# A decoder layer on one core: first loads in order of need, an early exponential table, and a centring placed ahead of its wait

## The chip, the cores and the metric

The kernel runs on one core of one Trainium2 chip. The metric is the device time of one execution in microseconds; lower is better. Times are medians of several runs; the profile is of one further execution.

## The reference

One post-norm decoder layer for 8 batches of 112 rows with 256 features, all in 32-bit floating point. LN is the mean and variance normalisation without gain.

```
x = LN(x + W4(softmax((xW1+b1)(xW2+b2)^T / 16) (xW3+b3)) + b4)              # first attention, one head
c = LNg(x + co(softmax(q(x) k(ctx)^T / 4 + mask) v(ctx)))                   # cross attention, 16 heads, 375 context rows
s = LNg(c + so(softmax(q(c) k(c)^T / 4) v(c)))                              # self attention, 16 heads
f = LNg(s + fo(gelu(fi(s))))                                                # feed-forward, 1024 wide
x = LN(x + f)
e = argmax(x . centroids)                                                   # one of 8 experts for each row
y = x + relu((LN(x) * gamma_e + beta_e) W1_e + b1_e) W2_e + b2_e
x = LN(alpha * y + (1 - alpha) * x),  alpha = sigmoid(x . centroid_e)
```

## The kernel before

The work is cut into steps of a batch (`aqk`, `as`, `at`, `av`, `ay` are the queries and keys, scores, transposed probabilities, values and output of the first attention; `ck`, `cv`, `cq`, `qk`, `cm`, `ct`, `pv` belong to the cross attention; `sqk`, `sv`, `sm`, `st` to the self attention; `f1` and `f2` to the feed-forward part). One string, `ORDER` (L62 to L77), lists the steps of all batches in one order, and each of TensorE, VectorE, ScalarE and GpSimd walks through that list (`STEPS`) and issues its own part of each step. Semaphores tie the engines together. TensorE's products for the steps go into two PSUM banks in turn (`bank_out`, `out_slot`), so a step on TensorE waits until VectorE has read the step two before it. Transposes and scores use further banks.

Some steps that the change and the prediction touch:

- `aw` forms the product of W3 and W4 on TensorE (L559) and VectorE copies it over W3 (L895); the later `av` use it.
- `ay`, `cy`, `sy`, `f2` end a sublayer. VectorE adds the residual (L936 or L939), takes mean and variance (`take_stats`, L862 and L865), GpSimd forms the reciprocal deviation (L1355, L1358).
- `ab`, `cb`, `sb`, `zb` normalise on VectorE (L946). For the feed-forward part `zf` does it in two linked instructions: L1003 subtracts the mean and multiplies by the gain `fog`, L1007 multiplies by the reciprocal deviation and adds the attention's input `x1`. Both stand behind the wait for GpSimd.
- `ax`, `cx`, `sx`, `zx` are transposes on TensorE (L496), copied out by VectorE (L955, L965). `sc` and `rk` choose the expert for each row and count places in its tile (L699, L707, L708; VectorE L1023 to L1060); `al` scatters the rows to their experts' slots (GpSimd L1407); `zn` takes statistics for the expert's normalisation.
- `ei`, `en` and `first` begin the first expert's tile while the last batch is still being chosen for; it is loaded by L432, normalised by L1071 and multiplied at L504. Behind the list come the tiles of the experts.

The order of the loads is SyncE's (L386 to L411) and, in the beginning, ScalarE's (L1222 to L1225). TensorE warms up at the start with six 128 by 128 products of the identity (L530). It does so again behind four steps near the end of the list, by a table of counts (L60):

```
WARM = {("sc", 6): 8, ("rk", 6): 6, ("zx", 7): 6, ("ei", 0): 4}
```

A 32-bit product appears in the profile as two matmul records, so six products are 12 records.

Of the kernel before, what the change touches and what calls it, by code (L numbers as in the profile page):

```python
# [8 lines left out]
ALU = mybir.AluOpType  # L9
# [3 lines left out]
B, S, D, KX = 8, 112, 256, 375  # L13
# [46 lines left out]
WARM = {("sc", 6): 8, ("rk", 6): 6, ("zx", 7): 6, ("ei", 0): 4}  # L60
# [77 lines left out]
def decoder_layer(nc, xT, xrow, ctxT, mask, weights, fi, fo, cols, rows, vb, b2rows, expert_rows, moe, x_slots, x_more, out):  # L138
    ctx = ExitStack()
    with ctx:  # L140
# [115 lines left out]
        scal = sb("scal", [128, 3])  # L256

# [41 lines left out]
        def col(name, i=0, p=128):  # L299
# [4 lines left out]
        consts_in, b4_in, cob_in, rows_in, v_bias_in, x_first_in, x_second_in, x_early_in, x_late_in, xrow_first_in, xrow_in, zero_in, moe_b2_in = [sem(n) for n in (  # L304
            "consts_in", "b4_in", "cob_in", "rows_in", "v_bias_in", "x_first_in", "x_second_in", "x_early_in", "x_late_in", "xrow_first_in", "xrow_in", "zero_in", "moe_b2_in")]
# [79 lines left out]
        def _(sp):  # L385
            sp.dma_start(xT_sb[:, 0:1], xT[:, 0:1]).then_inc(x_first_in, 16)  # L386
            sp.dma_start(wA[:, 0:1], weights[:, 0:1]).then_inc(w_first, 16)
            sp.dma_start(wA[:, 1:2], weights[:, 1:2]).then_inc(w_second, 16)
            sp.dma_start(consts[:, :], cols).then_inc(consts_in, 16)
            sp.dma_start(xT_sb[:, 1:2], xT[:, 1:2]).then_inc(x_second_in, 16)  # L390
            sp.dma_start(wA[:, 2:4], weights[:, 2:4]).then_inc(w_third, 16)
            sp.dma_start(xT_sb[:, 2:4], xT[:, 2:4]).then_inc(x_early_in, 16)
            sp.dma_start(R["b4"], rows[:, 0:D].to_broadcast([S, D])).then_inc(b4_in, 16)
            sp.dma_start(resid[0:S, 0:4], xrow[:, 0:4]).then_inc(xrow_first_in, 16)
            for u in range(B):
                if u >= 2:

                    sp.wait_ge(out_full, 1 + max(OUT["ck", C * (u - 1) - 1], OUT["cv", KC * (u - 1) - 1]))
                sp.dma_start(context[:, u % 2], ctxT[u]).then_inc(ctx_in[u % 2], 16)
                if u >= 2:  # L400

                    sp.wait_ge(scores_masked, H * (u - 1))
                sp.dma_start(masks[0:S, u % 2], mask[u:u + 1].to_broadcast([S, KX])).then_inc(mask_in[u % 2], 16)
                if u == 0:
                    sp.dma_start(xT_sb[:, 4:8], xT[:, 4:8]).then_inc(x_late_in, 16)
                    sp.dma_start(resid[0:S, 4:8], xrow[:, 4:8]).then_inc(xrow_in, 16)
                if u == 1:

                    sp.wait_ge(out_free, OUT["ax", 0] + 1)
                    sp.dma_start(wC[:, 3:4], weights[:, 7:8]).then_inc(w_out, 16)  # L410
                    sp.dma_start(wS, weights[:, 8:12]).then_inc(w_self, 16)  # L411
# [45 lines left out]
        def _(pe):  # L457
# [73 lines left out]
            for stage, i in STEPS:  # L531
# [1010 lines left out]
```

## Time and profile before

| | |
|---|---|
| median of 3 runs | 400.49 us (400.34 to 400.58) |
| profiled execution | 399.32 us |
| its span in the profile | 397.6 us |
| TensorE busy | 383.7 us, 97% of the span |
| VectorE busy | 268.1 us, 67% |
| ScalarE busy | 236.3 us, 59% |
| GpSimd busy | 130.3 us, 33% |
| chain that ended last | TensorE 91%, VectorE 4%, GpSimd 2%, issue 2% |

The profile's engine names are PE for TensorE (PEld its weight loads), DVE for VectorE, ACT for ScalarE, POOL for GpSimd and SP for SyncE; a q behind one is its queue or sequencer. The chain is followed back from the last instruction to what released each step. Busy TensorE is not TensorE at its peak, since ends of matmuls are modelled.

### The profile page before, as it was taken

How to read it: one execution, taken by the hardware profiler on the slowest of the kernel's cores; microseconds unless marked ns; L12 is line 12 of the kernel's file. 1: busy time of each engine (PE TensorE's matmuls, PEld its weight loads, DVE VectorE, ACT ScalarE, POOL GpSimd, SP SyncE). 2: the span in 40 equal slices, each digit the busy share in tenths (PEclk: the TensorE clock that was granted, in tenths of full speed). 3: DMA queues.
4: the chain of work that ended last, by engine and by line, in shares of the span. 5: the costliest groups of instructions: out<-in, count | busy, mean ns of one | idle time of the engine just before them, and what ended most of it. 6: DMA issues, size and time to landing. Idle time of an engine off the chain costs nothing.

```text
span 397.6 us, 10377 instructions
## 1 busy us (share of the span) xinstructions
PE 383.7 (97%) x3696; PEld 325.8 (82%) x3696; DVE 268.1 (67%) x931; ACT 236.3 (59%) x808; POOL 130.3 (33%) x258
## 2 busy tenths in 40 slices
PE   7999999999999999999999999999989999999992
PEld 7876887987878878788888898887978998999671
DVE  5377857887678676696886843768868776434431
ACT  1114958778898888989999975685411232332230
POOL 5242212422115041032321311544173636751321
PEclk9999999999999999999999999999999999999998
DMA  6963180430010100600000000991195234499300
GB/s 203 285 143 134 39 213 33 166 105 2 17 43 19 40 2 19 252 0 20 2 2 3 2 2 2 377 430 42 26 398 248 63 123 120 143 397 422 135 15 32
DMA packets 11415, 46.93 MB, mean 118 GB/s; under 512 B 1552, under 2 KB 6128, under 8 KB 9200
## 3 DMA queue, kind: packets, MB, share of 16 engines
q1 hardware_dynamic: 8896, 31.79, 23.0%
q0 software_dynamic: 1920, 12.35, 8.0%
q10 hardware_dynamic: 544, 2.08, 1.8%
q8 instruction: 32, 0.52, 0.6%
q14 instruction: 23, 0.19, 0.1%
HBM read 41.31 MB, written 4.91 MB: 116 GB/s over the span
## 4 chain that ended last, share of the span: by engine, by line
PE 91%; DVE 4%; POOL 2%; issue 2%; ACT 0%; POOLq 0%; DVEq 0%; ACTq 0%
PE bank_pt L648 15%; PE bank_out L489 12%; PE bank_scores L504 7%; PE bank_out L515 7%; PE bank_out L670 7%; PE bank_scores L632 7%; PE bank_out L475 5%; PE bank_pt L683 5%; PE bank_out L693 5%; PE bank_out L482 5%; PE bank_out L544 3%; PE bank_scores L638 2%; PE bank_out L496 1%; PE bank_pt L576 1%; PE bank_out L586 1%
## 5 line engine op out<-in xcount | busy, mean ns | idle before, releaser
L1244 ACT ACTIVATE arena<-arena,negmaxc 112x375 f32<-112x375 f32 x128 | 77.3, 608 | 12.0 <-DVE negmaxc L989 11.7
L989 DVE CUSTOM_DVE_ANT_0 arena<-bank_scores,arena 112x375 f32<-112x375 f32 x128 | 65.5, 541 | 18.0 <-PE bank_scores L638 13.7
L1264 ACT ACTIVATE arena<-bank_pt 125x448 f32<-125x448 f32 (+1 forms) x128 | 66.1, 546 | 18.9 <-PE bank_pt L648 17.9
L648 PE MATMUL bank_pt<-ident,arena 112*125 112x112 f32 (+1 forms) x512 | 70.6, 272 | 0.0
L648 PEld LDWEIGHTS bank_pt<-ident,arena 112*125 112x125 f32 (+1 forms) x512 | 62.5, 175 | 9.2 <-issue 1.4
L489 PE MATMUL bank_out<-arena 128*112 128x256 f32 (+1 forms) x224 | 57.3, 383 | 0.0
L1255 ACT ACTIVATE arena<-bank_scores,negmaxs 112x112 f32<-112x112 f32 x128 | 43.4, 355 | 4.4 <-DVE negmaxs L995 4.1
L489 PEld LDWEIGHTS bank_out<-arena 128*112 128x112 f32 (+1 forms) x224 | 37.2, 182 | 5.9 <-issue 0.6
L1300 ACT ACTIVATE arena<-bank_scores,consts 128x128 f32<-128x128 f32 x64 | 18.2, 368 | 39.4 <-PE bank_scores L504 39.4
L1355 POOL TENSOR_TENSOR vareps<-meanvar,scal 112x1 f32<-112x1 f32 (+1 forms) x49 | 10.2, 207 | 89.0 <-DVE meanvar L865 80.2
L504 PE MATMUL bank_scores<-arena 128*128 128x128 f32 x256 | 30.4, 277 | 0.9 <-DVE arena L1161 0.9
L504 PEld LDWEIGHTS bank_scores<-arena 128*128 128x128 f32 x256 | 29.7, 192 | 1.8 <-issue 1.5
L632 PE MATMUL bank_scores<-arena 32*112 32x375 f32 x256 | 28.8, 519 | 0.2 <-issue 0.2
L693 PE MATMUL bank_out<-arena 128*112 128x256 f32 x128 | 29.0, 381 | 0.0
L515 PE MATMUL bank_out<-arena 128*128 128x256 f32 x128 | 29.0, 380 | 0.0
L683 PE MATMUL bank_pt<-arena 128*128 128x224 f32 (+1 forms) x160 | 28.4, 326 | 0.0
L1358 POOL TENSOR_TENSOR rstd<-vareps,scal 112x1 f32<-112x1 f32 (+1 forms) x49 | 27.1, 554 | 3.8
L670 PE MATMUL bank_out<-arena 125*32 125x112 f32 (+1 forms) x1024 | 28.3, 260 | 0.0
L1279 ACT ACTIVATE arena<-bank_pt,consts 128x224 f32<-128x224 f32 (+1 forms) x40 | 13.5, 409 | 23.1 <-PE bank_pt L683 23.1
L1255 ACT ACTIVATION_READ_ACCUMULATOR arena<-bank_scores,negmaxs 112x1 f32 x128 | 26.5, 207 | 0.0
L515 PEld LDWEIGHTS bank_out<-arena 128*128 128x128 f32 x128 | 23.8, 191 | 2.8
L693 PEld LDWEIGHTS bank_out<-arena 128*112 128x112 f32 x128 | 22.2, 177 | 4.5
(189 smaller groups left out, 688.0 us busy)
## 6 DMA issues: line engine op xcount, KB each, us to landing
arena<-moe SPq DMA_DIRECT2D x8, 2048.0 KB, 13.2
arena<-ctxT SPq DMA_DIRECT2D x8, 375.0 KB, 3.4
arena<-mask SPq DMA_DIRECT2D x8, 164.1 KB, 3.0
x_slots<-arena SPq DMA_DIRECT2D x8, 130.0 KB, 3.1
arena<-x_slots SPq DMA_DIRECT2D x8, 130.0 KB, 2.3
arena<-weights SPq DMA_DIRECT2D x1, 1024.0 KB, 5.5
arena<-fi SPq DMA_DIRECT2D x1, 1024.0 KB, 5.7
arena<-fo SPq DMA_DIRECT2D x1, 1024.0 KB, 8.4
```

Of the source, the lines that this page charges most:

```text
L489: last = mm(dst[0:rows, 0:D], src[:, k], w[:, k], start=k == 0, stop=k == C - 1)
L504: last = mm(bank[2 * (t % 2) + f // 4][:, f % 4 * 128:(f % 4 + 1) * 128], w1[:, c, f * 128:(f + 1) * 128], xsT[:, t % 2, c], start=c == 0, ...
L515: last = mm(bank[6 + t % 2][:, 0:D], hidT[:, t % 2, f], w2[:, f], start=f == 0, stop=f == FC - 1)
L632: last = mm(score_bank[j][0:S, 0:KX], qzC[at, u % 2, m, p], keysT[at, u % 2, m], start=True, stop=True)
L648: last = nc.tensor.transpose(dst[0:kp, j * S:(j + 1) * S], probs[0:S, (n % 2) * HG + j, c * kp:(c + 1) * kp], ident[0:S, 0:S])
L670: last = mm(dst[32 * j:32 * j + 32, at:at + S], v[:, c, cols:cols + 32], probsT[0:kp, (2 * h + p) % RT, c, j * S:(j + 1) * S], start=p == ...
L683: last = mm(dst[:, at * n:(at + 1) * n], fi_sb[:, k, f * 128:(f + 1) * 128], x3T[:, k, batches[0] * S:batches[0] * S + n], start=k == 0, s ...
L693: last = mm(dst[0:S, 0:D], hiddenT[:, q % 2, f, j * S:(j + 1) * S], fo_sb[:, f], start=f == 0, stop=f == FC - 1)
L989: v.tensor_tensor_reduce(out=probsC[0:S, i % (2 * HG)], in0=score_bank[j][0:S, 0:KX], in1=masks[0:S, u % 2], scale=-1.0, scalar=3.0e38, op ...
L1244: a.activation(probsC[0:S, i % (2 * HG)], probsC[0:S, i % (2 * HG)], ACT.Exp, bias=negmax["c"][0:S, u, at:at + 1], scale=-1.0, accum_out=s ...
L1255: a.activation(probsS[0:S, (i % 2) * HG + j], score_bank[j][0:S, SELF_AT:SELF_AT + S], ACT.Exp, bias=negmax["s"][0:S, u, at:at + 1], accum ...
L1264: a.activation(probsT[0:kp, n % RT, c], pt_bank[PT[stage, i] % RP][0:kp, 0:HG * S], ACT.Copy).then_inc(pt_free, 1)
```

## The change

Four edits; the list of steps keeps its order but for the warm-ups' new name in it.

1. SyncE issues the first loads in another order and in other pieces. The first weight goes out on ScalarE's queue, without a wait; all others go out on SyncE's. The cross attention's weights come in two loads (a new semaphore `w_query` for the query's), the residual rows of batches 0 to 3 in two, and the two value biases in two.
2. ScalarE applies the exponential to one column of the identity at the start, into a tile that nothing reads.
3. The first instruction of `zf` is issued in `f2`, right behind the statistics; `zf` then waits for both.
4. The warm-ups near the end are steps of their own (`wm`), each of four products.

```
-WARM = {("sc", 6): 8, ("rk", 6): 6, ("zx", 7): 6, ("ei", 0): 4}
+WARM = 4
...
-    "rk zb zf f1 room rk zn f1 al zb zn zx f2 sc zf rk zx en zb zn sc al ei al rk first*4 tot first*4 ")
+    "rk zb zf f1 room rk zn f1 al zb zn zx f2 sc wm*2 zf rk wm zx wm en zb zn sc al ei wm al rk first*4 tot first*4 ")
...
             sp.dma_start(xT_sb[:, 0:1], xT[:, 0:1]).then_inc(x_first_in, 16)
-            sp.dma_start(wA[:, 0:1], weights[:, 0:1]).then_inc(w_first, 16)
             sp.dma_start(wA[:, 1:2], weights[:, 1:2]).then_inc(w_second, 16)
             sp.dma_start(consts[:, :], cols).then_inc(consts_in, 16)
             sp.dma_start(xT_sb[:, 1:2], xT[:, 1:2]).then_inc(x_second_in, 16)
+            sp.dma_start(xT_sb[:, 2:4], xT[:, 2:4]).then_inc(x_early_in, 16)
             sp.dma_start(wA[:, 2:4], weights[:, 2:4]).then_inc(w_third, 16)
-            sp.dma_start(xT_sb[:, 2:4], xT[:, 2:4]).then_inc(x_early_in, 16)
             sp.dma_start(R["b4"], rows[:, 0:D].to_broadcast([S, D])).then_inc(b4_in, 16)
-            sp.dma_start(resid[0:S, 0:4], xrow[:, 0:4]).then_inc(xrow_first_in, 16)
...
+            sp.dma_start(resid[0:S, 0:2], xrow[:, 0:2]).then_inc(xrow_first_in, 16)
+            sp.dma_start(wC[:, 1:3], weights[:, 5:7]).then_inc(w_cross, 16)
+            sp.dma_start(context[:, 0], ctxT[0]).then_inc(ctx_in[0], 16)
+            sp.dma_start(v_bias[:, 0], vb[0:1].to_broadcast([128, D])).then_inc(v_bias_in, 16)
+            sp.dma_start(resid[0:S, 2:4], xrow[:, 2:4]).then_inc(xrow_second_in, 16)
...
+            sp.dma_start(wC[:, 0:1], weights[:, 4:5]).then_inc(w_query, 16)
...
                 elif stage == "cq":
+                    if i == 0:
+                        pe.wait_ge(w_query, 16)
...
-
-                for n in range(WARM.get((stage, i), 0)):
-                    if n == 0:
+                elif stage == "wm":
+                    if i == 0:
                         pe.wait_ge(probs_ready, PROBS["sm", GROUPS - 1] + HG)
-                    mm(bank[0][:, 0:128], ident[:, :], ident[:, :], start=True, stop=True)
+                    for n in range(WARM):
+                        mm(bank[0][:, 0:128], ident[:, :], ident[:, :], start=True, stop=True)
...
                     take_stats(k)
+                    if stage == "f2":
+                        dve.wait_ge(stats_ready, k + 1)
+                        link(v.scalar_tensor_tensor(ybuf[0:S, k % NR], ybuf[0:S, k % NR], meanvar[0:S, k % NR, 0:1], R["fog"],
+                                                    ALU.subtract, ALU.mult))
+                        centred[i] = chain[0]
...
                     k = open_norm(stage, i)
-                    link(v.scalar_tensor_tensor(ybuf[0:S, kf % NR], ybuf[0:S, kf % NR], meanvar[0:S, kf % NR, 0:1], R["fog"],
-                                                ALU.subtract, ALU.mult))
-                    linked()
+                    dve.wait_ge(dve_chain, centred[i])
                     dve.wait_ge(x1_biased, KEPT["cq", i] + 1)
...
-            act.wait_ge(w_first, 16)
-            act.dma_start(wC[:, 0:3], weights[:, 4:7]).then_inc(w_cross, 16)
-            act.dma_start(R["cob"], rows[:, D:2 * D].to_broadcast([S, D])).then_inc(cob_in, 16)
-            act.dma_start(v_bias, vb.unsqueeze(0).to_broadcast([128, 2, D])).then_inc(v_bias_in, 16)
-            act.dma_start(spread[0:S, 2:].rearrange("p r d -> p (r d)"), rows[:, 2 * D:].to_broadcast([S, (len(ROWS) - 2) * D]))\
-                .then_inc(rows_in, 16)
+            act.dma_start(wA[:, 0:1], weights[:, 0:1]).then_inc(w_first, 16)
+            act.wait_ge(setup, 1)
+            a.activation(table_loaded[:, :], ident[:, 0:1], ACT.Exp)
```

ScalarE at the start, before: four loads, then the first exponential (L1234, step `as`) with its table load.

```order
L1222 DMA arena<-weights 128x1536 [waits w_first]
L1223 DMA arena<-rows 112x256
L1224 DMA arena<-vb 128x512
L1225 DMA arena<-rows 112x2048
L1234 ACT_TABLE_LOAD [waits negmax_ready]
L1234 ACTIVATE arena,sumsa<-bank_pt,negmaxa 112x112 [waits consts_in]
```

And in the changed kernel:

```order
L1233 DMA arena<-weights 128x512
L1235 ACT_TABLE_LOAD
L1235 ACTIVATE table_loaded<-ident 128x1 [waits setup]
L1243 ACTIVATE arena,sumsa<-bank_pt,negmaxa 112x112 [waits negmax_ready,consts_in]
L1249 ACTIVATE arena<-bank_pt 112x112 [waits pt_full]
```

The table load stands ahead of any wait, and one load of data is left in this queue.

VectorE from `f2` of batch 4 on, before: L939 adds the residual, L1003 and L1007 are `zf` of batch 4; then comes `f2` of batch 5.

```order
L939 TENSOR_TENSOR arena<-bank_out1,arena 112x256 [waits out_full,resid_ready,norm_done]
L862 BN_STATS stats<-arena 112x6 [waits out_free]
L865 BN_AGGR meanvar<-stats 112x2 [waits dve_chain]
L946 TENSOR_SCALAR arena<-arena,meanvar,rstd 112x256 [waits rstd_ready]
L1003 SCALAR_TENSOR_TENSOR arena<-arena,meanvar 112x256 [waits norm_done,rstd_ready]
L1007 SCALAR_TENSOR_TENSOR arena<-arena,rstd,xrows 112x256 [waits x1_biased,dve_chain]
L862 BN_STATS stats<-arena 112x6 [waits norm_done]
L865 BN_AGGR meanvar<-stats 112x2 [waits dve_chain]
L939 TENSOR_TENSOR arena<-bank_out0,arena 112x256 [waits out_full,resid_ready,norm_done]
```

The same stretch in the changed kernel, where L948 is the addition, L953 the centring and L1019 the scaling:

```order
L948 TENSOR_TENSOR arena<-bank_out1,arena 112x256 [waits out_full,resid_ready,norm_done]
L871 BN_STATS stats<-arena 112x6 [waits out_free]
L874 BN_AGGR meanvar<-stats 112x2 [waits dve_chain]
L953 SCALAR_TENSOR_TENSOR arena<-arena,meanvar 112x256 [waits stats_ready]
L960 TENSOR_SCALAR arena<-arena,meanvar,rstd 112x256 [waits rstd_ready]
L1019 SCALAR_TENSOR_TENSOR arena<-arena,rstd,xrows 112x256 [waits dve_chain,x1_biased,norm_done,rstd_ready]
L871 BN_STATS stats<-arena 112x6 [waits norm_done]
L874 BN_AGGR meanvar<-stats 112x2 [waits dve_chain]
L948 TENSOR_TENSOR arena<-bank_out0,arena 112x256 [waits out_full,resid_ready,norm_done]
```

The centring of batch 4 now stands ahead of `sb` of batch 7 (L960), and only the scaling waits for `rstd_ready`.

## Rows read from the trace of the kernel before

**Rows 1.** Stretches: length, busy us (records) of each engine, clock, DMA share, GB/s

```profile
60.00:100.00 40.00, 39.98 (x493) 32.81 (x482) 32.15 (x112) 32.15 (x112) 11.23 (x23) 1.00 0.21 73
...
292.00:302.00 10.00, 8.26 (x60) 7.35 (x59) 7.74 (x22) 2.26 (x9) 6.03 (x12) 1.00 1.01 427
313.80:321.50 7.70, 7.22 (x64) 6.84 (x63) 6.95 (x31) 1.01 (x3) 3.25 (x9) 1.00 0.49 171
...
330.51:338.00 7.49, 7.49 (x52) 7.08 (x53) 4.91 (x19) 2.28 (x8) 5.26 (x7) 1.00 0.39 113
```

**Rows 2.** Timeline of the start: start us, us, engine, line, tiles, [idle before]

```profile
1.57 2.93 PE L530 MATMUL bank_scores<-ident 128*128 128x128 f32 x12 [1.57 <-POOL ident L1320]
1.71 0.42 SPq L388 DMA_DIRECT2D arena<-weights  x1
...
4.30 2.35 PEld L544 LDWEIGHTS bank_out<-arena 128*128 128x128 f32 x16
...
7.80 1.95 PE L544 MATMUL bank_out<-arena 128*128 128x112 f32 x16
...
8.36 1.28 ACT L1234 ACT_TABLE_LOAD   x1 [8.36 <-DVE negmaxa L911]
...
9.65 0.35 ACT L1234 ACTIVATE arena<-bank_pt,negmaxa 112x112 f32<-112x112 f32 x1
...
10.15 0.31 PE L581 MATMUL bank_pt<-ident,arena 112*112 112x112 f32 x1 [0.40 <-ACT arena L1234]
```

**Rows 3.** Chain of waits, first 20 us: start us, us, what

```profile
10.46 1.77 PE bank_out L559 x8
...
18.64 0.10 PE bank_pt L581
```

**Rows 4.** DMA issues: tiles, queue, count, KB each, median us from issue to landing

```profile
arena<-x_slots SPq DMA_DIRECT2D x8, 130.0 KB, 2.3
...
arena<-weights SPq DMA_DIRECT2D x3, 256.0 KB, 3.0
...
arena<-weights SPq DMA_DIRECT2D x1, 512.0 KB, 5.7
```

**Rows 5.** Chain of waits, 292 to 302 us

```profile
294.14 0.58 POOL rstd L1358
...
294.74 0.96 DVE arena L1003
...
295.72 0.84 DVE arena L1007
...
297.23 0.44 DVE arena L939
...
299.78 0.50 DVE arena L1007
```

**Rows 6.** Timeline, 294 to 298 us, GpSimd and TensorE

```profile
294.69 0.71 POOL L1418 TENSOR_TENSOR arena<-arena 112x256 f32<-112x256 f32 x1
...
297.80 0.38 PE L496 MATMUL bank_out<-ident,arena 112*128 112x112 f32 x2 [1.05 <-DVE arena L939]
```

**Rows 7.** Chain of waits, 313 to 322 us

```profile
313.85 0.43 DVE arena L939
...
316.30 0.49 DVE arena L1003
...
318.96 0.38 DVE arena L1071
...
321.44 0.36 PE bank_out L707 x2
```

**Rows 8.** Timeline of the last gaps, 313 to 331 us

```profile
313.92 2.03 PE L732 MATMUL bank_scores<-ident 128*128 128x128 f32 x16
...
315.71 0.33 SPq L432 DMA_DIRECT2D arena<-x_slots  x1
...
330.51 1.24 PE L504 MATMUL bank_scores<-arena 128*128 128x128 f32 x9 [0.91 <-DVE arena L1161]
```

More of the change, by code:

```diff
@@ L256, in decoder_layer @@
         scal = sb("scal", [128, 3])
+        table_loaded = sb("table_loaded", [128, 1])
         lower = sb("lower", [S, S])
@@ new lines, in _ @@
+            sp.dma_start(wC[:, 1:3], weights[:, 5:7]).then_inc(w_cross, 16)
+            sp.dma_start(context[:, 0], ctxT[0]).then_inc(ctx_in[0], 16)
+            sp.dma_start(v_bias[:, 0], vb[0:1].to_broadcast([128, D])).then_inc(v_bias_in, 16)
+            sp.dma_start(resid[0:S, 2:4], xrow[:, 2:4]).then_inc(xrow_second_in, 16)
+            sp.dma_start(R["cob"], rows[:, D:2 * D].to_broadcast([S, D])).then_inc(cob_in, 16)
+            sp.dma_start(wC[:, 0:1], weights[:, 4:5]).then_inc(w_query, 16)
@@ new lines, in _ @@
+            sp.dma_start(masks[0:S, 0], mask[0:1].to_broadcast([S, KX])).then_inc(mask_in[0], 16)
+            sp.dma_start(context[:, 1], ctxT[1]).then_inc(ctx_in[1], 16)
+            sp.dma_start(xT_sb[:, 4:8], xT[:, 4:8]).then_inc(x_late_in, 16)
+            sp.dma_start(masks[0:S, 1], mask[1:2].to_broadcast([S, KX])).then_inc(mask_in[1], 16)
+            sp.dma_start(spread[0:S, 2:].rearrange("p r d -> p (r d)"), rows[:, 2 * D:].to_broadcast([S, (len(ROWS) - 2) * D]))\
+                .then_inc(rows_in, 16)
@@ new lines, in _ @@
+            sp.dma_start(resid[0:S, 4:8], xrow[:, 4:8]).then_inc(xrow_in, 16)
+            sp.dma_start(v_bias[:, 1], vb[1:2].to_broadcast([128, D])).then_inc(v_bias_late_in, 16)
+            sp.wait_ge(out_free, OUT["ax", 0] + 1)
+            sp.dma_start(wC[:, 3:4], weights[:, 7:8]).then_inc(w_out, 16)
+            sp.dma_start(wS, weights[:, 8:12]).then_inc(w_self, 16)
+            for u in range(2, B):
+                sp.wait_ge(out_full, 1 + max(OUT["ck", C * (u - 1) - 1], OUT["cv", KC * (u - 1) - 1]))
@@ L407, in _ @@
[L407 to L411, printed above, removed]
                 if u == 2:
@@ L807, in _ @@
             v = nc.vector
-            chain = [0]
+            chain, centred = [0], {}
             def link(ins):
@@ L905, in _ @@
                     if i == 0:
-                        dve.wait_ge(v_bias_in, 16)
+                        dve.wait_ge(v_bias_late_in, 16)
                     heads_of(vrows[0:S, i % 2], full(slot)[0:S, 0:D], row_bias["s"][0:S]).then_inc(out_free, 1)
@@ L1375, in _ @@
                         pool.wait_ge(out_free, OUT["aw", 0] + C + 1)
-                    pool.wait_ge(xrow_first_in if i < 4 else xrow_in, 16)
+                    pool.wait_ge((xrow_first_in, xrow_second_in)[i // 2] if i < 4 else xrow_in, 16)
                     g.tensor_tensor(resid[0:S, i], resid[0:S, i], R["b4"], ALU.add).then_inc(resid_ready, 1)
```

13 lines of the change are left out of this document (3 added, 10 removed).

## Prediction

> **What bounds the kernel now.** I read the stretches of time first. In the middle TensorE has no gap (39.98 us busy of 40.00), and it has one in only two long stretches: 8.26 of 10.00 us busy between 292 and 302, and 7.22 of 7.70 between 313.8 and 321.5 [rows 1]. So a change of waits can pay only at the start, around 297 and around 317; anywhere else the next matmul is ready before TensorE is free, and a shift made earlier is simply carried along. Then I read the timeline and the chain of waits at these three places.
>
> At the start TensorE warms up with 12 matmul records from 1.57 on, and the first load of real weights begins at 4.30 [rows 2]. The table of the exponential is loaded at 8.36, in 1.28 us, because nothing used ScalarE's table before; the exponential follows at 9.65, and the transpose of its result (`at` 0) starts at 10.15 after 0.40 us of idle TensorE [rows 2]. At the second place the chain goes through GpSimd and VectorE: reciprocal deviation at 294.14 to 294.72, then the centring of batch 4 (L1003, 0.96 us), the scaling (L1007, 0.84), statistics, then batch 5's L939 at 297.23 [rows 5]. TensorE idles 1.05 us until that L939 has emptied the bank that the transpose L496 wants [rows 6]. At the third place the chain is VectorE's alone, one instruction behind the other from 313.85 to the choice of the expert, which lets TensorE go on at 321.44 [rows 7].
>
> **The sum, part by part.**
>
> *Table load.* The load leaves the path. Without it the exponential would start at about 8.36 instead of 9.65 and end 1.28 us earlier. But TensorE is busy with `aqk` 1 until 7.80 + 1.95 = 9.75 [rows 2], so of the 1.28 us only the 0.40 of idle can be had. A transpose that comes without a wait costs 0.10 us on the path (18.64), the one that ends a wait 0.31 in that view: the matmuls behind it start at 10.46 now [rows 3], and could at 9.75 + 0.10 = 9.85. That is 0.61 us. The products `aw` behind it last 1.77 us and then wait for VectorE's copy, as before, so the 0.61 is kept. Term: **-0.6**; bounds -0.4 (the idle alone) and -0.8 (0.2 more from an earlier first weight). The load itself, put ahead of everything on an engine that is idle until 8.36, costs nothing. Cover: the 7 us of idle ScalarE.
>
> *Order of the first loads.* Only those that land near their use matter. The third and fourth weights (512 KB) take 5.7 us from issue; their load L391 is the third behind L388, which starts at 1.71, at some 0.47 us each, so they are on their way from about 3.1 to 8.8 [rows 2, 4]; they are issued at the same place in time, with 224 KB of x now ahead of them instead of behind, and with no load of ScalarE's queue beside them. They have to be there at 9.85. The x that was behind them takes no longer than that either, so 9.85 should hold. All later loads (context, masks, rows, later x) were waited for by TensorE nowhere, and SyncE, which now issues 21 loads in a row at some 0.4 us each (L388 in [rows 2]) and a little more for the large ones, is through by about 13 us, before any of the late ones is used. The smaller first piece of the residual rows lands sooner, and nobody was waiting for GpSimd's addition to it. Term: 0.
>
> The first weight now goes out on ScalarE's queue, beside x. It lands just before TensorE's first use at 4.30, and the warm-up ends there too (1.57 + 2.93 = 4.50) [rows 2], so an earlier landing gives 0.2 at most, and I take 0. It could also land later. The Trainium skill (DMA: Bandwidth & Descriptors, "Issuing engines are not separate DMA queues") says that loads issued from different engines run on the same 16 DMA engines and interleave, so that only issue time is saved; by that rule the first weight shares bandwidth with x and the second weight. That becomes a rival below.
>
> *Centring ahead of the wait.* All eight centrings (0.49 us each where nothing disturbs, like the one at 316.30 [rows 7]) move from behind the wait for the reciprocal deviation to right behind the statistics; no instruction is added. What matters is the chain from 294.74 to the scaling of batch 5 at 299.78, 5.04 us [rows 5]. From it go batch 4's centring with its gap, 295.72 - 294.74 = 0.98, since VectorE idles ahead of it now. Its 0.96 was twice the usual, beside GpSimd's L1418 [rows 6]; the scaling that takes its place stays slow (0.84), since that GpSimd work is still there. Batch 5's centring stays inside the chain, only earlier, and waits about 0.1 for its own statistics. So 0.98 - 0.07 = 0.9. In detail: L939 of batch 5 starts at 297.23 - 0.98 = 296.25 and ends at 296.7; TensorE is free at 297.80 - 1.05 = 296.75, so the transpose L496 follows almost at once; batch 5's scaling starts at 299.78 - 0.9 = 298.9. From there to the next long matmul group everything hangs on that scaling. What is late next is still VectorE, so no second gain. Term: **-0.9**; bounds: -0.4 if only TensorE's visible 1.05 is cut and half of it comes back as waits ahead of the next transposes, and -1.0, all of it.
>
> *The centrings elsewhere.* Batches 0 to 3 lie where TensorE has no gap; their neighbours on VectorE come 0.5 us later, inside the slack. Term 0. In batch 6 the token slots are 0.5 us later relative to the rest, so GpSimd's scatters and then the load L432 (issued 315.71, landing in 2.3, so at 318.0) move to 318.5; its reader L1071 comes at 318.96 [rows 4, 7, 8]. It fits, with 0.4 to spare. In batch 7 the centring moves from behind to ahead of the expert choice of batch 6, inside a chain that has no idle: the 0.49 stays, the added wait for statistics costs 0.05. Term: **+0.05**; bounds 0 and +0.3 (if L432's landing becomes the wait).
>
> *Warm-up matmuls.* 24 become 20: the counts by place were 8, 6, 6, 4 and are 8, 4, 4, 4. They stand in gaps that VectorE's chain sets; each costs 2.03 / 8 = 0.25 us of TensorE [rows 8], and the four removed only make gaps longer. One gap, after the first eight, also grows by the 0.5 of the centring. Term 0, if the clock holds.
>
> Sum: -0.6 - 0.9 + 0.05 = **-1.45 us**. The profiled execution took 399.32 us with a span of 397.6; it becomes about 397.9. The median of the runs is 400.49, 1.2 above the profiled one; I subtract the same from it: **399.0 us**.
>
> **The rivals.**
>
> *The first weight lands late.* This is the mechanism of the shared engines: the first weight's packets take turns with those of x and of the second weight. At the latest it lands where the second lands today, 1.71 + 3.0 = 4.7 [rows 2, 4], 0.4 after 4.30, and all TensorE work moves by that: 399.0 + 0.4 = 399.4 us. Against it: it is issued some 0.45 us sooner than now.
>
> *The third weights land late.* A microsecond past 8.8 would reach 9.85, and beyond that the start's 0.6 is eaten: 399.6 us. Against it: less is in flight beside them than now.
>
> *The middle gives nothing.* TensorE's 1.05 us is filled, but the transposes behind it wait as long as before. For it: GpSimd works beside VectorE there and could slow batch 5's part too. Against it: the chain of waits names L1003 itself. 399.9 us.
>
> *The clock falls in the last gaps.* This is the one on the slower side. The granted clock reads 1.00 in all stretches shown, so 2.4 GHz, but the first 12 records took 2.93 us, 0.244 each, against 2.03 us for 16, 0.127 each, in the last gap [rows 1, 2, 8]: after an idle stretch TensorE works at half pace for at least 2.9 us, which costs 1.4. With fewer warm-ups I get gaps of about 0.65 (ahead of `rk` 6) and 0.7 us (ahead of `rk` 7). If the clock went down at both, 2.8 us would be lost: 399.0 + 2.8 = 401.8 us. Against it: TensorE idled 0.91 us before the L504 at 330.51, and was then busy 7.49 of 7.49 us at 1.00 [rows 1, 8]. It decides only if gaps below 0.9 us are enough.
>
> *The edits don't act.* A second table load ahead of the first real exponential, or a scaling that still waits at the old place. The instruction order shows one load only and the centring right behind the statistics, so the little that is left is that some other work absorbs both gains: 400.4 us.
>
> **Chances.** Forecast 0.64; first weight late 0.05; third weights late 0.07; middle gives nothing 0.10; clock 0.07; no effect 0.07. A measurement of this kernel can tell about 0.2% from no change, which is 0.8 us: 399.69 and 401.29 are the limits. The forecast lies beyond, and of the two rivals of the start about half: faster 0.70. Slower is the clock's and a little more: 0.08. The rest, 0.22, is within. The range: the best bounds together (-0.8 - 1.0) give 398.7, and 0.4 below that allows for what a wait that I do not see gives back; upward it takes in the single failures, 399.4, 399.6 and 399.9, and 0.4 more for the two bounds of the last stretch: 398.3 to 400.3.
>
> **What would show it.** In the changed profile: the table load before 4 us; `at` 0 ready ahead of TensorE, no idle there, and `aw` done near 11.6; near 294 the scaling as the first VectorE work after the reciprocal deviation, and less than 1 us of idle TensorE between 292 and 302 (1.74 now); from 313 on the same chain, all of it 1.5 us earlier. It is wrong if `aw` waits for its weights, if the idle time between 292 and 302 stays above 1.5 us, or if matmuls behind 320 take the 0.244 us of the start.

## The result, and the profile after

The change takes **398.78 us** (median of 13 runs, 398.48 to 400.12), the kernel before 400.48 in the same comparison (13 runs, 399.37 to 401.81). The ratio is **0.9974, 95% interval 0.9963 to 0.9985**: faster by 0.26%. The forecast was 399.0. The ratio is the comparison's own estimate from all runs and not the quotient of the two medians: it stands for some 1.0 us, the medians differ by 1.70.

The two profiled executions do not show that difference: 399.32 us before and 399.41 after, spans 397.6 and 397.7. The one before is below all 13 timed runs of its kernel, the one after lies 0.6 above its median. So the traces can say where TensorE's work moved, and the sizes of effects have to be read at single places and in medians. Below, a "shift" is how much later a matmul starts than the same matmul in the other trace; a change of the shift at one place is what that place costs or gives.

The stretches of the changed kernel, columns as in [rows 1]:

```profile
60.00:100.00 40.00, 40.00 (x492) 32.78 (x483) 32.04 (x112) 32.33 (x114) 11.20 (x23) 1.00 0.20 73
292.00:302.00 10.00, 9.00 (x65) 7.92 (x63) 7.81 (x23) 2.26 (x9) 6.90 (x14) 1.00 1.00 422
313.80:321.50 7.70, 6.40 (x56) 5.98 (x55) 7.00 (x32) 1.01 (x3) 3.27 (x9) 1.00 0.51 171
330.51:338.00 7.49, 7.41 (x51) 7.03 (x52) 5.05 (x19) 2.28 (x8) 5.15 (x7) 1.00 0.38 108
```

Between 292 and 302 TensorE's idle time fell from 1.74 to 1.00 us. Between 313.8 and 321.5 it rose from 0.48 to 1.30, where four warm-ups are gone.

**The start.** Timeline of the changed kernel:

```profile
1.22 1.28 ACT L1235 ACT_TABLE_LOAD   x1 [1.22 <-PEq L1542]
2.51 0.20 ACT L1235 ACTIVATE table_loaded<-ident 128x1 f32<-128x1 f32 x1
...
4.47 2.96 PE L551 MATMUL bank_out<-arena 128*128 128x112 f32 x16
...
8.39 1.95 PE L551 MATMUL bank_out<-arena 128*128 128x112 f32 x16
8.96 0.35 ACT L1243 ACTIVATE arena<-bank_pt,negmaxa 112x112 f32<-112x112 f32 x1 [6.25 <-DVE negmaxa L920]
10.18 0.26 PE L588 MATMUL bank_pt<-ident,arena 112*112 112x112 f32 x1
10.28 1.90 PE L566 MATMUL bank_out<-arena 128*128 128x256 f32 x8
```

The table is there at 2.50, and the transpose L588 (`at` 0, L581 before) has no idle time ahead of it. But `aqk` 1, whose 16 records start at 7.80 before [rows 2], starts at 8.39, 0.59 later, and L588 at 10.18 instead of 10.15. The shift falls from +0.59 to +0.03 at this transpose. So the table gives its 0.56, and in this execution as much was lost ahead of it, in the first 16 products; the section on the surprises comes back to that.

**Batch 1's centring.** In the changed kernel the centring is L953, the maxima for ScalarE's exponential L1009, the exponential L1264 and the Gelu L1288; the transposes L657 write into the bank that the Gelu has to empty first. Timeline after:

```profile
252.06 0.51 DVE L953 SCALAR_TENSOR_TENSOR arena<-arena,meanvar 112x256 f32<-112x256 f32 x1
...
252.49 0.61 DVE L1009 TENSOR_REDUCE negmaxs<-bank_scores 112x4 f32<-112x448 f32 x1
...
253.19 0.35 ACT L1264 ACTIVATE arena<-bank_scores,negmaxs 112x112 f32<-112x112 f32 x1 [0.56 <-DVE negmaxs L1009]
...
254.66 1.28 ACT L1288 ACT_TABLE_LOAD   x1
...
255.96 0.79 ACT L1288 ACTIVATE arena<-bank_pt,consts 128x224 f32<-128x224 f32 x2
...
256.79 0.60 PE L657 MATMUL bank_pt<-ident,arena 112*112 112x112 f32 x4 [0.29 <-ACT arena L1288]
```

and the same work before:

```profile
252.08 0.59 DVE L995 TENSOR_REDUCE negmaxs<-bank_scores 112x4 f32<-112x448 f32 x1
...
252.76 0.35 ACT L1255 ACTIVATE arena<-bank_scores,negmaxs 112x112 f32<-112x112 f32 x1
...
254.23 1.28 ACT L1279 ACT_TABLE_LOAD   x1
...
255.52 0.78 ACT L1279 ACTIVATE arena<-bank_pt,consts 128x224 f32<-128x224 f32 x2
...
256.43 0.55 PE L648 MATMUL bank_pt<-ident,arena 112*112 112x112 f32 x4
```

The centring went ahead of the maxima. Everything behind them on ScalarE starts 0.43 to 0.44 later, a second table load (the Gelu's) among it, and TensorE now waits 0.29 us for L1288. TensorE ran 0.13 ahead of before in this stretch and is 0.36 behind from 256.79 on: **+0.49 us**.

**Batch 3's centring.** Timeline after, near 276; L969 copies what the product L708 reads:

```profile
275.15 0.51 DVE L953 SCALAR_TENSOR_TENSOR arena<-arena,meanvar 112x256 f32<-112x256 f32 x1
...
275.58 0.61 DVE L1009 TENSOR_REDUCE negmaxs<-bank_scores 112x4 f32<-112x448 f32 x1
...
276.12 0.37 DVE L969 COPY arena<-bank_out 128x224 f32<-128x224 f32 x1
...
276.64 0.53 PE L708 MATMUL bank_out<-consts,arena 128*112 128x8 f32 x4 [0.35 <-DVE arena L969]
```

Another **+0.33**: this product started at 275.95 before.

**Batch 4's centring**, the one that the forecast was about. Timeline after:

```profile
295.05 0.57 POOL L1367 TENSOR_TENSOR rstd<-vareps,scal 112x1 f32<-112x1 f32 x1
...
295.65 0.95 DVE L1019 SCALAR_TENSOR_TENSOR arena<-arena,rstd,xrows 112x256 f32<-112x256 f32 x1 [1.46 <-POOL rstd L1367]
...
297.27 0.42 DVE L948 TENSOR_TENSOR arena<-bank_out,arena 112x256 f32<-112x256 f32 x1
...
297.84 0.38 PE L503 MATMUL bank_out<-ident,arena 112*128 112x112 f32 x2 [0.40 <-DVE arena L948]
```

and the scatter ahead of the reciprocal deviation on GpSimd, before (L1407) and after (L1416):

```profile
292.81 1.02 POOL L1407 DMA_INDIRECT x_slots<-xrows,token_slot  x1 [0.26 <-POOL xrows L1396]
```

```profile
293.50 1.24 POOL L1416 DMA_INDIRECT x_slots<-xrows,token_slot  x1 [0.26 <-POOL xrows L1405]
```

The scaling is the first VectorE work after the reciprocal deviation, as it should be, and TensorE's wait is 0.40 instead of 1.05 [rows 6]. TensorE came to this place 0.69 late and leaves it 0.04 late: **-0.65**. That is the 0.98 of the centring less two things. The scatter, which now has the centring beside it on VectorE (L953, from 293.38 on), takes 1.24 us instead of 1.02, so the reciprocal deviation comes 0.22 later; and the scaling takes 0.95 us instead of 0.83. e5 has the same two numbers (1.23 and 0.95) with this one centring moved, against 1.02 and 0.83 in e11.

**The tail.** Timeline after (L716 is L707 of [rows 7], L511 is L504 of [rows 8]):

```profile
316.56 0.36 PE L716 MATMUL bank_out<-chosen,ones 112*112 112x8 f32 x2 [0.66 <-DVE onehot L1044]
...
321.43 0.36 PE L716 MATMUL bank_out<-chosen,ones 112*112 112x8 f32 x2 [0.64 <-DVE onehot L1044]
...
330.59 2.58 PE L511 MATMUL bank_scores<-arena 128*128 128x128 f32 x21 [0.91 <-DVE arena L1173]
```

The first choice of an expert comes later, the last at the same time as before (321.44): nothing gained, nothing lost. Behind the last gap 21 records take 2.58 us, 0.123 each, which is full pace (0.127 in the warm-up at 313.92 [rows 8]).

In this pair of traces the eight centrings thus cancel: 0.49 + 0.33 - 0.65 = +0.17, and -0.05 by 321.

### The profile page after: what moved, and what is told of

The parts are those of the page before. It is cut to its first block, busy times and chain, and to the rows that moved or that the text cites. A ratio compares the mean times of both kernels' runs of the same rounds, so it can differ in the third digit from the quotient of the medians.

```text
span 397.7 us, 10365 instructions
## 1 busy us (share of the span) xinstructions
PE 383.5 (96%) x3688; PEld 325.1 (82%) x3688; DVE 268.1 (67%) x931; ACT 236.6 (59%) x809; POOL 129.9 (33%) x258
## 4 chain that ended last, share of the span: by engine, by line
PE 89%; DVE 5%; POOL 3%; issue 2%; ACT 1%; DVEq 0%; POOLq 0%; ACTq 0%
PE bank_pt L657 14%; PE bank_out L496 12%; PE bank_scores L511 7%; PE bank_out L522 7%; PE bank_out L679 7%; PE bank_scores L641 7%; PE bank_out L489 5%; PE bank_out L482 5%; PE bank_pt L692 5%; PE bank_out L702 4%; PE bank_out L551 4%; PE bank_scores L647 2%; PE bank_out L503 1%; PE bank_pt L583 1%; PE bank_out L593 1%
## 5 line engine op out<-in xcount | busy, mean ns | idle before, releaser
L1253 ACT ACTIVATE arena<-arena,negmaxc 112x375 f32<-112x375 f32 x128 | 77.3, 608 | 11.9 <-DVE negmaxc L1003 11.6
L1003 DVE CUSTOM_DVE_ANT_0 arena<-bank_scores,arena 112x375 f32<-112x375 f32 x128 | 65.5, 542 | 18.0 <-PE bank_scores L647 13.7
L657 PE MATMUL bank_pt<-ident,arena 112*125 112x112 f32 (+1 forms) x512 | 70.6, 272 | 0.3 <-ACT arena L1288 0.3
L657 PEld LDWEIGHTS bank_pt<-ident,arena 112*125 112x125 f32 (+1 forms) x512 | 62.5, 175 | 9.7 <-issue 1.4
L1264 ACT ACTIVATE arena<-bank_scores,negmaxs 112x112 f32<-112x112 f32 x128 | 43.4, 355 | 5.8 <-DVE negmaxs L1009 4.6
L511 PE MATMUL bank_scores<-arena 128*128 128x128 f32 x256 | 30.4, 276 | 0.9 <-DVE arena L1173 0.9
L511 PEld LDWEIGHTS bank_scores<-arena 128*128 128x128 f32 x256 | 29.7, 192 | 1.8 <-issue 1.5
L1288 ACT ACTIVATE arena<-bank_pt,consts 128x224 f32<-128x224 f32 (+1 forms) x40 | 13.5, 408 | 22.5 <-PE bank_pt L692 22.4
L1264 ACT ACTIVATION_READ_ACCUMULATOR arena<-bank_scores,negmaxs 112x1 f32 x128 | 26.6, 208 | 0.0
```

What stands on the lines that cost most here:

```text
L511: last = mm(bank[2 * (t % 2) + f // 4][:, f % 4 * 128:(f % 4 + 1) * 128], w1[:, c, f * 128:(f + 1) * 128], xsT[:, t % 2, c], start=c == 0, ...
L657: last = nc.tensor.transpose(dst[0:kp, j * S:(j + 1) * S], probs[0:S, (n % 2) * HG + j, c * kp:(c + 1) * kp], ident[0:S, 0:S])
L1003: v.tensor_tensor_reduce(out=probsC[0:S, i % (2 * HG)], in0=score_bank[j][0:S, 0:KX], in1=masks[0:S, u % 2], scale=-1.0, scalar=3.0e38, op ...
L1253: a.activation(probsC[0:S, i % (2 * HG)], probsC[0:S, i % (2 * HG)], ACT.Exp, bias=negmax["c"][0:S, u, at:at + 1], scale=-1.0, accum_out=s ...
L1264: a.activation(probsS[0:S, (i % 2) * HG + j], score_bank[j][0:S, SELF_AT:SELF_AT + S], ACT.Exp, bias=negmax["s"][0:S, u, at:at + 1], accum ...
```

## The experiments

The theory after this reading: the table is worth 0.6; of the centrings only batch 4's pays, and batches 1 and 3 give it back through VectorE's order. The rival: the centring does pay about 0.9 in total, as predicted, and the traces mislead, since the profiled run before is a lucky one. Three sets ran (e1 to e4, e5 to e8, e9 to e12), each with the kernel before on the same chip; its medians were 399.81, 399.93 and 400.00, so 0.5 to 0.7 below the 400.48 of the first comparison. The ratios are again not those of the medians: for e2 the ratio says -0.3 us where the medians say -0.56, and its interval includes no effect.

| kernel | median us (range, runs) | minus before | ratio, 95% interval |
|---|---|---|---|
| e1: change without early centring | 398.47 (398.40 to 399.11, 7) | -1.34 | 0.9963, 0.9938 to 0.9988 |
| e2: early table alone | 399.25 (398.54 to 399.98, 11) | -0.56 | 0.9993, 0.9983 to 1.0003 |
| e3: new loads alone | 399.79 (399.28 to 400.41, 11) | -0.02 | 0.9996, 0.9983 to 1.0008 |
| e4: early centring alone | 400.34 (400.04 to 400.56, 11) | +0.53 | 1.0012, 1.0003 to 1.0021 |
| e5: change, only batch 4 early | 398.42 (397.88 to 400.70, 12) | -1.51 | 0.9972, 0.9956 to 0.9987 |
| e6: change, only batches 1 and 3 early | 400.44 (399.57 to 401.07, 12) | +0.51 | 1.0015, 1.0005 to 1.0026 |
| e7: e1, first weight on SyncE's queue | 399.11 (398.33 to 399.93, 12) | -0.82 | 0.9977, 0.9966 to 0.9987 |
| e8: the change again | 398.86 (398.45 to 400.04, 10) | -1.07 | 0.9967, 0.9954 to 0.9981 |
| e9: early table, first context sooner | 399.58 (398.93 to 401.75, 12) | -0.42 | 0.9997, 0.9982 to 1.0011 |
| e10: e1 with the old warm-ups | 398.84 (398.33 to 399.66, 12) | -1.16 | 0.9972, 0.9956 to 0.9988 |
| e11: e1 again | 399.05 (398.44 to 399.92, 12) | -0.95 | 0.9975, 0.9963 to 0.9986 |
| e12: e5 again | 398.08 (397.94 to 398.96, 6) | -1.92 | 0.9960, 0.9944 to 0.9976 |

### e1 to e4: the parts one by one

e1 puts the centring back behind its wait:

```
-                    if stage == "f2":
-                        dve.wait_ge(stats_ready, k + 1)
-                        link(v.scalar_tensor_tensor(ybuf[0:S, k % NR], ybuf[0:S, k % NR], meanvar[0:S, k % NR, 0:1], R["fog"],
-                                                    ALU.subtract, ALU.mult))
-                        centred[i] = chain[0]
...
-                    dve.wait_ge(dve_chain, centred[i])
+                    link(v.scalar_tensor_tensor(ybuf[0:S, kf % NR], ybuf[0:S, kf % NR], meanvar[0:S, kf % NR, 0:1], R["fog"],
+                                                ALU.subtract, ALU.mult))
+                    linked()
```

> The changed kernel with the centring back behind its wait; loads, early table and warm-ups as in the change. Theory A (the prediction's sum): the centring is worth 0.9 us, so this is 0.9 us slower than the change, about 0.8 us faster than before (ratio 0.998). Theory B (read off the trace of the change): the centring wins 0.65 us near 297 but delays the maxima and the exponentials of ScalarE by 0.49 us near 256 and 0.33 us near 276, so it is worth nothing; then this is as fast as the change or 0.2 us faster (ratio 0.9955 to 0.996), and TensorE idles about 1 us near 297 and not at 256.

e2 is the kernel before with two lines added, and the tile that they write:

```
+            act.wait_ge(setup, 1)
+            a.activation(table_loaded[:, :], ident[:, 0:1], ACT.Exp)
             act.wait_ge(w_first, 16)
```

> The kernel before with the early exponential alone. Theory A: 0.6 us faster than before (ratio 0.9985), the transpose of batch 0's probabilities starts without idle TensorE. Theory B says the same for this edit. Theory C (the early load frees nothing, since TensorE's first products set the time): ratio 1.000.

e3 is the kernel before with the whole new order of loads, and neither table, centring nor new warm-ups; against e1:

```
-            a.activation(table_loaded[:, :], ident[:, 0:1], ACT.Exp)
...
-WARM = 4
+WARM = {("sc", 6): 8, ("rk", 6): 6, ("zx", 7): 6, ("ei", 0): 4}
```

> The kernel before with the new order and pieces of the first loads alone. Theory A: no change (ratio 1.000, within 0.2 us). Theory C: the gain of the whole change that the centring and the table do not explain, about 1.1 us, is in the loads, through an earlier or steadier start of TensorE (ratio 0.997). Rival: the first weight lands 0.2 us later, as it did in the profiled run of the change (0.23 us of idle TensorE before 4.47), so 0.2 to 0.6 us slower.

e4 is the kernel before with the centring of all eight batches moved, which is the lines that e1 takes out:

```
                     take_stats(k)
+                    if stage == "f2":
+                        dve.wait_ge(stats_ready, k + 1)
...
+                        centred[i] = chain[0]
```

> The kernel before with the centring of all eight batches ahead of its wait, nothing else. Theory A: 0.9 us faster (ratio 0.9978). Theory B: between no change and 0.2 us slower (ratio 1.000 to 1.0005); TensorE idles 0.3 us before a transpose near 256 that waits for ScalarE's Gelu, and 0.4 instead of 1.05 near 297.

The centring alone makes the kernel slower, by 0.53 us, with an interval that excludes no effect. In its trace TensorE is moved by +0.49 near 256, +0.33 near 276, -0.63 at 298 and +0.17 from there to 321, so +0.36. The rival has fallen. The table alone is worth 0.56 in medians, with an interval that includes no effect. The traces are firmer: in each of the eleven with the early table the shift against before falls by 0.56 or 0.57 at the transpose of `at` 0, and that transpose has no wait. The loads alone do nothing measurable. But e1, which is table and loads together, lies at -1.34, more than the sum of its parts. And the trace of e4 has a wait that no other trace has (timeline; L482 is the first product on the context, `ck` 0):

```profile
20.84 1.50 PE L482 MATMUL bank_out<-arena 128*128 128x375 f32 x4 [0.16 <-DMA arena<-ctxT]
```

It starts there 0.57 later than before (20.27); 0.25 of that was lost in the first products, and 0.32 is new here. In the old order of loads the first context can come too late for TensorE. That gave a theory for the excess, which e9 takes up.

e4 also has the old warm-ups, and its tail differs from the change's. The transposes that follow the first choice of an expert (at 317.25 in e4, 316.56 in the change) and the copy that reads them, in e4 and then in the change:

```profile
319.08 0.36 PE L496 MATMUL bank_out<-ident,arena 112*128 112x112 f32 x2
...
319.55 0.39 DVE L960 COPY arena<-bank_out 128x224 f32<-128x224 f32 x1
```

```profile
317.95 0.36 PE L503 MATMUL bank_out<-ident,arena 112*128 112x112 f32 x2
...
318.63 0.38 DVE L969 COPY arena<-bank_out 128x224 f32<-128x224 f32 x1
```

The copy comes 2.30 us behind the choice in e4 and 2.07 in the change. In e4 twelve warm-up records instead of eight stand between the choice and the transposes, and with the choice 0.5 later they no longer fit into idle time. So early centring with the old warm-ups costs another 0.23 there.

### e5, e6 and e8: which batches pay

e5 keeps the change but centres only batch 4 ahead of the wait; e6 has `(1, 3)` in its place; e8 is the change itself.

```
-                    if stage == "f2":
+                    if stage == "f2" and i in (4,):
...
+                    if i not in centred:
...
+                        centred[i] = chain[0]
                     dve.wait_ge(dve_chain, centred[i])
```

> The change as it is, but only batch 4's centring (the one whose wait opened the 1.05 us gap at 297.80) stands ahead of the wait; the other seven stand behind it as before. Theory (the other seven cost, this one pays): in the trace TensorE gets back 0.6 to 0.7 us at 297.8 and loses nothing at 256.8 and 276.6, so the time lies 0.5 to 0.8 us below the change and 0.4 to 0.7 below the kernel with the early table and the new loads alone (398.47 where before was 399.81), near 397.9 by that standard. Rival (the gap at 297.8 is covered by slack behind it, so no centring pays): equal to the early table and new loads alone, within 0.2 us.

> The change as it is, but only the centrings of batches 1 and 3 (at 252.06 and 275.15 in the trace of the change) stand ahead of the wait. Theory (these two delay VectorE's maxima, by them ScalarE's exponentials, the Gelu table load and the products that wait for the Gelu): TensorE loses about 0.5 us at the product of L657 near 256.8 and about 0.3 at L708 near 276.6 and gains nothing at 297.8; 0.6 to 0.9 us slower than the early table and new loads alone. Rival (the two shifts came from elsewhere, the other centrings too): less than 0.3 us slower, with the idle times at 256.8 and 276.6 gone or elsewhere.

> The change itself once more, beside the three others on the same chip. Theory: 0.5 to 0.8 us above the kernel with batch 4 alone, within 0.3 us of the kernel with batches 1 and 3 alone but below it (it also has the gain at 297.8), and 0.2 to 0.4 below the change's sum without the centring's gain. Against before 1.0 to 1.8 us lower. Rival (the full early centring pays as predicted, 0.9 us): below every one of the other three.

Timeline of e5 at the gap, then of e11 (no early centring) at the same place:

```profile
296.37 0.38 PE L503 MATMUL bank_out<-ident,arena 112*128 112x112 f32 x2 [0.40 <-DVE arena L948]
```

```profile
297.78 0.38 PE L503 MATMUL bank_out<-ident,arena 112*128 112x112 f32 x2 [1.05 <-DVE arena L948]
```

and of e6 at its two places:

```profile
255.96 0.60 PE L657 MATMUL bank_pt<-ident,arena 112*112 112x112 f32 x4 [0.29 <-ACT arena L1292]
```

```profile
276.07 0.53 PE L708 MATMUL bank_out<-consts,arena 128*112 128x8 f32 x4 [0.58 <-DVE arena L969]
```

Against e1's trace e6 loses 0.50 at 256 and 0.61 at 276 and wins nothing; e5 shifts nowhere behind the start but at 297, by -0.65. In medians of the same set, e6 is 1.33 us slower than e7 (no early centring) and e5 0.69 faster. So both halves of the theory hold. What the theory had wrong is the size of e6: it was to lie within 0.3 of e8 and lies 1.58 above it. Part of that is e8's gain at 297 (0.64 in its trace); and in e8 batch 3 costs 0.33 at 276, in e6 0.61. TensorE comes there about equally late in both; but in e6 batch 2's centring is again behind its wait (L1018 at 270.76, idle 0.18 before it), and from there on VectorE is some 0.2 later against TensorE than in the change. Effects of this kind do not add up. The change itself, with +0.50, +0.33 and -0.64 in the trace of e8, is 0.25 faster than e7 in medians, where the trace says +0.14 up to 321: **the eight centrings together are worth nothing that these medians can tell from zero** with the change's loads, table and warm-ups. In e4, without these, they cost 0.53 in medians; its trace has 0.32 for the late context, which comes long before the first centring, and 0.23 for the old warm-ups.

### e7, e9 and e10: the first weight, the context, the warm-ups

e7, on e1:

```
+            sp.dma_start(wA[:, 0:1], weights[:, 0:1]).then_inc(w_first, 16)
             sp.dma_start(wA[:, 1:2], weights[:, 1:2]).then_inc(w_second, 16)
...
-            act.dma_start(wA[:, 0:1], weights[:, 0:1]).then_inc(w_first, 16)
```

> The early table and the new loads without early centring, but with the first weight back on SyncE's queue, ahead of the second, instead of ScalarE's queue. Theory (on ScalarE's queue the first weight lands later, since it is issued beside the second on SyncE's and both share the engines): the first product starts near 4.30 us instead of 4.47 to 4.53, aqk 1 does not wait for the second weight, and the time is 0.1 to 0.3 us lower. Rival (where the first product starts does not matter, since the pace of the first products is what sets the start): within 0.1 us, with a first-products duration as variable as before (2.3 to 3.3 us). If the second weight becomes late, up to 0.3 us slower.

```profile
4.57 0.71 PEld L552 LDWEIGHTS bank_out<-arena 128*128 128x128 f32 x3 [0.36 <-DMA arena<-weights]
```

On SyncE's queue the first weight is waited for as well, until 4.57 us (timeline of e7). On ScalarE's queue the first product started at 4.47 in the change, at 4.30 without a wait in e6 and at 4.29 in e10; over nine traces with it on that queue it is 4.29 to 4.61, over the five with SyncE's 4.30 to 4.57. So the landing varies from execution to execution by 0.3 us on either queue, and a difference of 0.1 between the queues can't be told. The rule cited ahead of the result (the Trainium skill, DMA: Bandwidth & Descriptors, "Issuing engines are not separate DMA queues") says that loads run on the same 16 DMA engines whichever engine issued them; two ranges that coincide agree with it. The theory falls: e7 is not faster than e1 (-0.82 against -1.34 and, for e11, -0.95).

e9, the kernel before with the early table, and on SyncE's queue:

```
+            sp.dma_start(context[:, 0], ctxT[0]).then_inc(ctx_in[0], 16)
             sp.dma_start(resid[0:S, 0:4], xrow[:, 0:4]).then_inc(xrow_first_in, 16)
             for u in range(B):
```

> The kernel before with the early exponential table, and of the new loads one thing alone: the first context's load is issued ahead of the first rows of the residual instead of behind them. Theory (the early table brings TensorE 0.6 us sooner to the first use of the context at ck 0, and in the old order of loads the context has landed there only just, in some executions not, as in the trace of the centring-only kernel, 0.57 us; so the table's gain is whole only where the context comes sooner): 0.9 to 1.2 us below before, like the kernel with the early table and all the new loads (1.34 below), and its slowest run under 400.3. Rival (the context is in time in most executions): like the early table alone, 0.4 to 0.7 us below before. If the residual's rows, now later, hold up the first sum, slower than that.

e9 comes out at -0.42, like the table alone, and its slowest run at 401.75. The rival holds: a late first context happens, but it is not what sets table and loads together apart from the table alone.

e10, on e1:

```
-WARM = 4
+WARM = {("sc", 6): 8, ("rk", 6): 6, ("zx", 7): 6, ("ei", 0): 4}
```

> Early table and new loads without early centring, and with the old table of warm-up products (24 at four places instead of 20 in five). Theory (the removed warm-ups stood in idle time): within 0.2 us of the same kernel with the new ones (e11); in the trace the column-sum products near 317.2 start about 0.7 us later and the product at 321.2 within 0.1 us. Rival (the warm-ups cost time at the tail, and their removal is what the measured sum has above the 0.6 of the table): 0.3 to 0.7 us slower than e11. If fewer warm-ups cost clock: 0.3 or more faster than e11.

e10 is 0.21 below e11, at the edge of what the expectation allowed for no effect, and in the traces both reach the last L716 at the same time (321.44 and 321.43). Four warm-ups more or fewer are worth nothing where the centring stands behind its wait; the tail of e4 above shows that they are worth 0.23 where it stands ahead.

### e11 and e12: the standards again

No new edit: e11 is e1, e12 is e5.

> Early table and new loads without early centring, once more, as the standard for the three others. Theory: 0.8 to 1.3 us below before (1.34 in its 7 runs, and 0.8 with the first weight on SyncE's queue in 12). Rival (its first result was luck, and only the table pays): 0.6 us.

> The change with the centring of batch 4 alone ahead of the wait, once more. Theory: 0.5 to 0.8 us below e11, 1.5 to 2.0 below before (first time: 1.51, and 0.69 below the kernel without centring that ran beside it). Rival (its gain at 297.8 is covered behind): within 0.2 us of e11.

The gain of batch 4 alone repeats: 0.97 us in medians, 0.64 in the traces (L503 at 296.43 instead of 297.78, of which 0.71 was lost by e11 at the start). e5 and e12 are the fastest kernels of the study: 1.51 and 1.92 below before, and by the medians of the same set e5 is 0.44 below the change. The intervals of e5 and e8 overlap, so that last step is shown by the traces (spans 396.2 and 396.3 against 397.7 and 398.2, of which some 0.6 to 1.3 is the start and 0.7 to 0.8 lies behind it) and not by the runs alone.

Most of what makes two traces of one kernel differ lies in the first 16 products. Taking the time from their end to the end of the span leaves it out:

| kernels | span less the end of the first 16 products, us |
|---|---|
| before; new loads alone (e3) | 390.76; 390.76 |
| early table alone (e2); e9 | 390.17; 390.16 |
| table and new loads (e1, e7, e11; e10 with the old warm-ups) | 390.17, 390.18, 390.14; 390.15 |
| the change, twice (after, e8) | 390.25; 390.26 |
| only batch 4 early, twice (e5, e12) | 389.52; 389.50 |
| only batches 1 and 3 early (e6) | 391.26 |
| early centring alone (e4) | 391.52 |

Where a kernel was profiled twice, the two agree within 0.03 us, and each edit has its price: the table -0.59, the loads 0.00, the warm-ups without early centring 0.00, the eight centrings +0.09 in the change, batch 4's alone -0.65, batches 1 and 3 alone +1.1. Together the change is -0.51 in its traces, behind the start.

## Why the prediction was right, and where it was wrong

**The time and the range** held: 399.0 for 398.78. But that is in good part luck. Of the sum of -1.45 the traces show -0.51 behind the start, and what else the medians show is not traced. And the forecast was taken off a median of 400.49, where the three later sets put the same kernel at 399.81 to 400.00; off those it would have been about 398.5, for 398.86 when the change ran again. In its own terms:

*Table load, -0.6:* right. The traces show -0.56 at the transpose and -0.59 in all (the medians of e2 say -0.56, with an interval that does not exclude zero), and in e1 the transpose starts at 9.93 without idle time, in spite of a first product 0.23 later. The detail "`aw` done near 11.6" was wrong for the profiled execution (10.28 + 1.90 = 12.18), because the first 16 products took 0.43 us longer and started 0.17 later, not because of weights.

*Order of the first loads, 0:* right for the loads alone (-0.02). The rival of the late first weight did come about in size (0.2 of its 0.4), but the SyncE queue shows the same lateness. The rival of the late third weights did not: `aw` follows its transpose at 10.28 without a wait.

*Centring near 297, -0.9:* right in mechanism, too large. It measured -0.65 in the change and -0.65 and -0.64 alone. The wait of 1.05 did not go; 0.40 of it stayed. The term took the scatter ahead of the reciprocal deviation and the scaling as they were; with the centring moved the one takes 0.22 longer and the other 0.12, and 0.98 - 0.22 - 0.12 is the 0.64 measured. The idle time between 292 and 302, which was to be under 1 us, came to 1.00.

*"The centrings elsewhere: their neighbours on VectorE come 0.5 us later, inside the slack. Term 0":* **this is the step that failed.** It should have read about +0.8. The reason given, that TensorE has no gap there, says that TensorE is the bound, and not how much room is left to those that feed it. The chain maxima, exponentials, Gelu table load, Gelu, product had under 0.2 us of it: it moved by 0.44 and left TensorE 0.29 idle. With batch 4's gain the eight centrings come to +0.09 instead of the -0.85 of the sum. The term was priced by TensorE's idle time, which is zero at any slack, large or small.

*Tail, +0.05, and warm-ups, 0:* right in size: L716 at 321.43 and 321.44, with TensorE 0.04 late before the tail. But the sign that the chain would run 1.5 us earlier from 313 on did not show in this pair of traces. And the warm-ups are 0 against before only because fewer of them stand behind the later choice; with the old ones the tail would have cost 0.23 more, by the trace of e4.

*The clock rival* did not come about: the two gaps were 0.66 and 0.64 us, for 0.65 and 0.7, and the records take 0.123 us behind the last gap.

*From the profiled execution to the median:* I took the profile's distance of 1.2 us to the median as a constant. It isn't: 399.41 was profiled where 397.9 was expected. The table (-0.6) and centrings of about zero explain some 0.6 us of the median; the change measured -1.70 and, again, -1.07. The change's own medians are 398.78 and 398.86; it is the kernel before that moved. The four kernels with table and new loads and no early centring (e1, e7, e10, e11) lie 1.34, 0.82, 1.16 and 0.95 below before, 1.07 on average, the table alone 0.56. **What the loads add to the table in medians, about 0.5 us, is not settled.** They add nothing alone, it is neither the first weight's queue, nor the first context, nor the warm-ups, and behind the first 16 products the profiled executions show none of it (390.14 to 390.18 with the loads, 390.17 without). It may be within the spread of the runs.

## What to carry to other kernels

To price work that moves ahead on a busy engine, don't ask whether the bound engine has a gap there, but how long before its need each of the displaced results comes: follow the next two or three consumers, across engines and table loads, to the product that reads them. A reordering by a rule for all batches can be right at one and wrong at the next; decide it by place, as here, where one centring of eight carries the whole gain. And when one profiled execution is compared with another, align them record by record and see where the distance changes: the spans alone said "no difference" here, and the time behind the first 16 products said 0.51 us, to a few hundredths.

## What the runs showed of the hardware that I had not expected

The first 16 products are the largest variable of this kernel. Timelines of e12 and of e8, the same instructions:

```profile
4.61 2.21 PE L551 MATMUL bank_out<-arena 128*128 128x112 f32 x16
```

```profile
4.56 3.41 PE L551 MATMUL bank_out<-arena 128*128 128x112 f32 x16
```

At the later pace 16 such records take 1.95 us. So in e12 almost all of them run at full pace and in e8 about twelve at half, 1.2 us apart; over the fourteen traces they take 2.13 to 3.41 us. TensorE did the same ahead of them in all: idle until 1.57, then twelve warm-up records in 2.93 us, at half pace. The clock column reads 1.00 from 4 to 8 us in both, but that says nothing here: the traces have no record of the granted clock before its rise. The first one, at full clock (2.4 GHz), stands at 5.03 us in e12 and at 7.49 in e8 (5.36 before, 6.46 in the change). From the first product to that record things run at half pace, and half of that stretch is lost: 1.95 + (7.49 - 4.56) / 2 = 3.41 in e8 and 1.95 + (5.03 - 4.61) / 2 = 2.16 in e12, for 3.41 and 2.21 measured. All fourteen traces come out within 0.06 us.

The Trainium skill (TensorE: Matmul & The Clock Gate, "What's actually happening") says that the point of the change from the lower to the full clock varies from run to run, and the traces agree: 4.79 us in e5 is the earliest, 7.49 the latest.

The mean clock of a whole execution is a poor guide to this. It is not taken from the start, which has no record, but from the end, where the granted clock falls to half at 392.3 to 395.6 us. In e10 it seems to tell the cases apart: the eight runs with 0.996 or 0.997 took 398.33 to 398.91 us, the four with 0.993 or 0.994 took 399.42 to 399.66. But the change's profiled execution and e11's have 0.997 and 0.993, and their first 16 products take 2.96 and 2.97 us; and the fastest run of e12 (397.94) is its one with 0.993.
